# Moving the next unit's norms and the second layer's residual sum into the projection phase, and a causal mask of 64x64 triangles

## What was changed

The mask is split: a rank-one term, one more row of the selector and of its weights, masks the block of later keys and earlier queries, and four 64x64 matmuls add the two triangles after it. NRM and its transposes get a second buffer, and the norms of unit u+1 are made between the projections of unit u, one chunk for every four. In the second layer the residual sum is made for chunk n in units 3 to 6, between the weight loads, from the rows already loaded for the norm, and goes through a new DRAM tensor `xsu`; the scan phase loads its residual from there. A wait for a count that the same engine has already waited for is no longer issued.

```diff
     def wait_ge(self, name, n):
-        if n > 0:
+        if n > self.seen.get(name, 0):
+            self.seen[name] = n
             self.engine.wait_ge(self.sems[name], n)
...
-    NRM = abuf("NRM", 8 * TQ, BF16)
+    NRM = [abuf(f"NRM{i}", 8 * TQ, BF16) for i in range(2)]
...
             for hf in range(2):
-                e.matmul(pb[:, hf * 512:(hf + 1) * 512], IDB[:, :], MNB[:, :].unsqueeze(1).broadcast_to([128, 4, 128]),
-                         start=True, stop=False)
-            for hf in range(2):
-                mm = e.matmul(pb[:, hf * 512:(hf + 1) * 512], NEGS[0:108, c0:c0 + 128],
-                              R[0:108, (2 * b + hf) * 512:(2 * b + hf + 1) * 512], start=False, stop=True)
+                e.matmul(pb[:, hf * 512:(hf + 1) * 512], NEGS[0:109, c0:c0 + 128],
+                         R[0:109, (2 * b + hf) * 512:(2 * b + hf + 1) * 512], start=True, stop=False,
+                         skip_group_check=True)
+
+            for r0 in (0, 64):
+                for hf in range(2):
+                    o0 = (r0 + 64 * hf) % 128
+                    out = pb[o0:o0 + 64, hf * 512:(hf + 1) * 512].rearrange("p (h i) -> p h i", i=128)
+                    mm = e.matmul(out[:, :, o0:o0 + 64], IDB[r0:r0 + 64, r0:r0 + 64],
+                                  MNB[r0:r0 + 64, :].unsqueeze(1).broadcast_to([64, 4, 64]), start=False, stop=True,
+                                  skip_group_check=True)
...
                 proj(dbank(("z", u, i))[:, :], gi, 1, 128).then_inc(s["z_mm"], 1)
+                if i % 4 == 3 and u + 1 < NU:
+                    norm_t(C + 4 + i // 4)
...
-                if C + 4 < NCH:
-                    norm_t(C + 4)
...
+            def n_step(i):
+
+                n = C + 4 + i // 4
+                if u + 1 == NU:
+                    return
+                if i % 4 == 0:
+                    n_stat(n)
+                if i % 4 == 1:
+                    n_bias(n)
+                if i % 4 == 2:
+                    xn(n)
+
             x_evict(0)
+            n_step(0)
...
+                if u + 1 < NU:
+                    if i % 4 == 1:
+                        n_rms(C + 4 + i // 4)
+                    if i % 4 == 2:
+                        n_x0(C + 4 + i // 4)
+                    if i % 4 == 3:
+                        nt_evict(C + 4 + i // 4)
...
-        def x_radd(j):
-            g_.wait_ge(f"xres_in{j % 2}", 16 * (j // 2 + 1))
-            g_.wait_ge("xu_in", 16 * (j - 15))
-            e.tensor_tensor(XRES[j % 2][:, :], XRES[j % 2][:, :], XU[:, :], ALU.add).then_inc(s["xradd"], 1)
+        def x_radd(n):
+            g_.wait_ge(*xin_sem(n))
+            g_.wait_ge("xu_in", 16 * (n - 15))
+            e.tensor_tensor(XU[:, :], XIN[n % 2][:, :], XU[:, :], ALU.add).then_inc(s["xradd"], 1)
...
                 wload(g + i)
+                if u in (3, 4, 5, 6) and i % 3 == 2:
+                    x_radd(C + 4 + (i - 5) // 3)
...
                     e.dma_start(R[r:r + 1, :], CUMP[t][:, c * 128:(c + 1) * 128]).then_inc(s["r_in"], 16)
-            if u == 0:
-                x0_store(4)
+
+            for n in range(C + 4, C + 8 if u + 1 < NU else C + 4):
+                if n < 16:
+                    x0_store(n)
+                else:
+                    xu_load(n)
+                    xsu_store(n)
+                if n + 2 < NCH:
+                    n_load(n + 2)
```

More of the change, by code:

```diff
@@ L87, in _prep_inputs @@
     g["identb"] = np.eye(128, dtype=bf)
-    mneg = np.where(np.arange(128)[:, None] > np.arange(128)[None, :], MNEG, 0.0)
-    g["mneg"] = mneg.astype(bf)
+    tri = np.where(np.arange(64)[:, None] > np.arange(64)[None, :], MNEG, 0.0)
+    g["mneg"] = np.concatenate([tri, tri]).astype(bf)
+    half = np.arange(128) // 64
+    g["mrow_t"] = np.tile(np.where(half == 0, MNEG, 0.0), H).reshape(1, H * 128).astype(bf)
+    g["mrow_s"] = np.tile(half, 4).reshape(1, TQ).astype(bf)
     sel = np.zeros((96, H, 128), np.float32)
@@ L100, in _prep_inputs @@
     return [dict(g, u=np.ascontiguousarray(u[c])) for c in range(NCORES)]
-SEMS = """const_in const2_in nwb_in xin_in0 xin_in1 xin2_in0 xin2_in1 x0_out0 x0_out1 x02_out0 x02_out1 xres_in0 xres_in1 x_out0 x_out1 xu_in r_in lnt_out ln2t_in
+SEMS = """const_in const2_in nwb_in xin_in0 xin_in1 xin2_in0 xin2_in1 x0_out0 x0_out1 x02_out0 x02_out1 xres_in0 xres_in1 x_out0 x_out1 xu_in xsu_out r_in lnt_out ln2t_in
 wr_in0 wr_in1 wr_in2 wr_in3 outw_in0 outw_in1 outw_in2 outw_in3 wh_in0 wh_in1 wh_in2 wh_in3 x1t_in0 x1t_in1 x1t_in2 x1t_in3
@@ L117, in __init__ @@
     def __init__(self, engine, sems):
-        self.engine, self.sems = engine, sems
+        self.engine, self.sems, self.seen = engine, sems, {}
     def wait_ge(self, name, n):
-        if n > 0:
+        if n > self.seen.get(name, 0):
+            self.seen[name] = n
             self.engine.wait_ge(self.sems[name], n)
@@ L137, in build_program @@
     din("ffw", [88, 128, 4096]); din("s3", [1, DM])
-    din("identb", [128, 128], BF16); din("mneg", [128, 128], BF16)
+    din("identb", [128, 128], BF16); din("mneg", [128, 64], BF16); din("mrow_t", [1, H * 128], BF16); din("mrow_s", [1, TQ], BF16)
     din("sel", [96, H * 128], BF16); din("cpat", [12, TQ], BF16)
@@ L142, in build_program @@
     x1s = nc.dram_tensor("x1s", [T, DM], F32)
+    xsu = nc.dram_tensor("xsu", [T, DM], F32)
     ln2d = nc.dram_tensor("ln2d", [2, 128, 8 * TF], BF16)
@@ L150, in build_program @@
     ID2 = sbuf("ID2", 64, BF16)
-    MNB = sbuf("MNB", 128, BF16)
+    MNB = sbuf("MNB", 64, BF16)
     ONES = sbuf("ONES", 1, BF16)
@@ L200, in build_program @@
     OUTW = abuf("OUTW", 16 * DM, BF16)
+    XIN = [abuf(f"XIN{i}", DM, F32) for i in range(2)]
+    XU = abuf("XU", DM, F32)
+    XN2 = abuf("XN2", DM, BF16)
     XRES = [abuf(f"XRES{i}", DM, F32) for i in range(2)]
-    XIN = [abuf(f"XIN{i}", DM, F32) for i in range(2)]
-    XN2 = abuf("XN2", DM, BF16)
-    XU = abuf("XU", DM, F32)
     attn.close()
@@ L320, in proj @@
                 mm = e.matmul(out, WR[:, g % 4 * 2048 + k * 256 + half * 128:g % 4 * 2048 + k * 256 + half * 128 + m],
-                              NRM[:, k * TQ:(k + 1) * TQ], start=(k == 0), stop=(k == 7))
+                              NRM[g // 17 % 2][:, k * TQ:(k + 1) * TQ], start=(k == 0), stop=(k == 7))
             return mm
@@ L330, in j0 @@
             if C == 0:
-                g_.wait_ge("const2_in", 16 * 3)
+                g_.wait_ge("const2_in", 16 * 5)
             e.transpose(pb[:, 256:288].bitcast(BF16), BSB[0:64, c0:c0 + 128], IDB[0:64, 0:64])
@@ L718, in o_evict @@
             g_.wait_ge("rstd", j + 1)
-            if j < 16:
-                g_.wait_ge(f"xres_in{j % 2}", 16 * (j // 2 + 1))
-            else:
-                g_.wait_ge("xradd", j - 15)
+            g_.wait_ge(f"xres_in{j % 2}", 16 * (j // 2 + 1))
             e.scalar_tensor_tensor(x, dbank(("o", j, hf))[:, :], RG[:, j % 2:j % 2 + 1], x,
@@ L770, in phase1 @@
             x_evict(1)
+            n_step(1)
             g_.wait_ge("dta", u + 1)
@@ L785, in phase1 @@
             e.tensor_copy(CUMP[1], CUM[:, :]).then_inc(s["dtc"], 1)
+            x_evict(3)
+            n_step(2)
             g_.wait_ge("dtc", 6 * u + 4)
@@ L793, in phase1 @@
             e.tensor_tensor(NEGS[64:96, :], DTV[:, :], MIDT, ALU.subtract).then_inc(s["negs"], 1)
-            for i in range(3, 16):
+            for i in range(4, 16):
                 x_evict(i)
-                if u == 0 and i == 14:
-                    n_stat(4)
+                n_step(i)
                 if i == 13:
@@ L801, in phase1 @@
             gmul(C, 0)
-            if u == 0:
-                n_bias(4)
             gmul(C, 1)
@@ L830, in phase2 @@
                     n2_bias(C - 2)
-                if C + 4 < NCH:
-                    xn(C + 4)
                 if c:
@@ L838, in phase2 @@
                     xt_evict(C + 1, 0)
-                if C + 5 < NCH:
-                    n_stat(C + 5)
                 if C % 16 == 0:
@@ L851, in phase2 @@
                     outw_scale(u // 4, 1)
-                if C + 5 < NCH:
-                    n_bias(C + 5)
                 if nxt:
@@ L952, in nt_evict @@
             tt = n % 4
-            nrm = NRM[:, :].rearrange("p (k t) -> p k t", t=TQ)[:, :, tt * 128:(tt + 1) * 128]
+            nrm = NRM[n // 4 % 2][:, :].rearrange("p (k t) -> p k t", t=TQ)[:, :, tt * 128:(tt + 1) * 128]
             e.copy(nrm, dbank(("nt", n))[:, :].bitcast(BF16).rearrange("p (k t) -> p k t", t=128)).then_inc(s["nt_ev"], 1)
@@ L1042, in phase1 @@
             cv(15)
-            if u == 0:
-                n_rms(4)
             if u and u != 4:
@@ L1054, in phase1 @@
             dd_exp(C + 1)
-            if u == 0:
-                n_x0(4)
         def phase2(u):
@@ L1076, in phase2 @@
                     ea_exp(C + 1, 2)
-                if C + 4 < NCH:
-                    nt_evict(C + 4)
                 if nxt:
                     cc_exp(C + 1, 0)
-                if C + 5 < NCH:
```

(33 more changed lines are left out.)

## The program it belongs to

```python
x = x + mamba(layernorm(x))         # two pre-norm SSD blocks, each with its own residual
x = x + ffn(layernorm(x))           # 1024 -> 4096 -> 4096 -> 4096 -> 1024, not changed here

def mamba(x):
    for i in range(2):
        x = x + block(rmsnorm(x, norm_w[i]), ...)
    return x

def block(u, ...):
    z, xBC, dt = split(u @ in_w.T)               # 1024 -> 2048 + 2176 + 32
    xBC = silu(causal_conv4(xBC)); dt = softplus(dt + dt_bias)
    # per head: cum = cumsum(dt * A); L[i, j] = exp(cum[i] - cum[j]) where i >= j, else 0
    y = (C @ B.T * L) @ (x * dt) + exp(cum) * (C @ state) + D * x
    y = y * silu(z); y = y * rsqrt(mean(y * y) + eps) * rms_w
    return y @ out_w.T
```

## Where the time went without the edit

| what | before |
|---|---|
| time, median of 3 | 4220.52 us (3978.31 to 4235.71) |
| the profiled execution: time, span | 3849.06 us, 3847.5 us |
| TensorE busy, share of the span | 3641.6 us, 95% |
| VectorE, ScalarE, GpSimd busy | 880.6, 871.4, 430.5 us |
| weight tile of the projections (WR), issue to landing, median | 6.2 us |

### Profiler output for the unedited kernel

How to read it: one execution, slowest core, us unless ns; L and a number is a source line. 1 busy time by engine, 2 the same in 40 slices (tenths; PEclk the granted TensorE clock), 3 DMA queues, 4 the chain that set the end, 5 groups by cost and what they waited for, 6 DMA issues and landing times.

```text
span 3847.5 us, 52468 instructions; the slowest of 8 cores (3834.4 to 3847.5 us)
## 1 busy us (share of the span) xinstructions
PE 3641.6 (95%) x20152; PEld 1686.6 (44%) x20504; DVE 880.6 (23%) x1543; ACT 871.4 (23%) x1367; POOL 430.5 (11%) x477
## 2 busy tenths in 40 slices
PE   7799998979889899999999999999999999999998
PEld 3344444444444444444444444444444444444443
DVE  4646446474745532100000000012210000000002
ACT  3545444344444431100000000001110000000000
POOL 3212213231222200000000000000000000000000
PEclk9899999989999999999999999999999999999999
DMA  8564462736454645655555555556444444444444
GB/s 173 125 117 115 101 128 72 142 108 112 109 103 102 130 94 77 108 78 76 77 76 76 76 76 76 75 107 121 77 77 77 75 76 75 76 76 77 77 72 113
DMA packets 96504, 363.36 MB, mean 94 GB/s; under 512 B 29852, under 2 KB 29992, under 8 KB 72360
## 3 DMA queue, kind: packets, MB, share of 16 engines
q0 software_dynamic: 46080, 264.26, 44.2%
q1 hardware_dynamic: 50184, 95.71, 7.6%
HBM read 585.64 MB, written 37.75 MB: 162 GB/s over the span
## 4 chain that ended last, share of the span: by engine, by line
PE 83%; DVE 7%; issue 5%; ACT 4%; DMA 2%; DVEq 0%; ACTq 0%; SPq 0%
PE EP L584 23%; PE DB L584 11%; PE YB L584 11%; PE YB L320 6%; PE DB L320 6%; PE EP L562 6%; PE DB L430 4%; PE YB L562 3%; PE DB L562 3%; PE EP L603 3%; ACT EG L991 2%; PE EP L459 1%; DVE G L700 1%; DVE CH L684 1%; PE YB L603 1%
## 5 line engine op out<-in xcount | busy, mean ns | idle before, releaser
L917 DVE TENSOR_TENSOR YM<-EP,S3B 128x512 f32<-128x512 f32 x16 | 11.0, 690 | 1942.7 <-PE EP L603 1942.4
L584 PE MATMUL EP<-GBUF,WH 128*128 128x512 bf16 x2007 | 442.5, 379 | 2.2
L584 PE MATMUL EP<-ABUF,WH 128*128 128x512 bf16 x2006 | 442.1, 379 | 2.2
L1265 POOL DMA_DIRECT2D WH<-ffw x172 | 90.8, 528 | 2323.8 <-PE EP L584 837.0
L584 PEld LDWEIGHTS EP<-ABUF,WH 128*128 128x128 bf16 x2048 | 200.7, 98 | 241.3
L584 PEld LDWEIGHTS EP<-GBUF,WH 128*128 128x128 bf16 x2048 | 200.7, 98 | 241.3
L430 PE MATMUL DB<-OUTW,G 128*128 128x512 bf16 x963 | 250.4, 419 | 36.0 <-DVE XT L690 16.6
L320 PE MATMUL YB<-NRM,WR 128*128 128x512 bf16 x993 | 239.0, 380 | 2.7 <-issue 1.6
L320 PE MATMUL DB<-NRM,WR 128*128 128x512 bf16 x997 | 239.3, 379 | 1.4
L562 PE MATMUL EP<-LN2T,WH 128*128 128x512 bf16 x1004 | 224.9, 379 | 1.1
L584 PE MATMUL DB<-GBUF,WH 128*128 128x512 bf16 x1004 | 222.6, 379 | 1.1
(11 more groups left out here) (164 smaller groups left out, 3753.4 us busy)
## 6 DMA issues: line engine op xcount, KB each, us to landing
WH<-ffw POOLq DMA_DIRECT2D x176, 1024.0 KB, 10.6
WR<-inw POOLq DMA_DIRECT2D x136, 512.0 KB, 6.2
XRES<-xs SPq DMA_DIRECT2D x32, 512.0 KB, 4.7
xs<-XRES SPq DMA_DIRECT2D x18, 512.0 KB, 2.8
OUTW<-outw POOLq DMA_DIRECT2D x8, 1024.0 KB, 20.1
XIN<-xs SPq DMA_DIRECT2D x16, 512.0 KB, 3.5
XU<-u SPq DMA_DIRECT2D x16, 512.0 KB, 4.5
x1s<-XRES SPq DMA_DIRECT2D x16, 512.0 KB, 2.8
```

The source lines that it names most:

```text
L584: mm = e.matmul(BANK[b0 + nh], wt[:, k * 128:(k + 1) * 128], src[:, k * TF + nh * 512:k * TF + nh * 512 + 512], start=(k == 0), stop=(k == ...
L1265: e.dma_start(WH[n % 4][:, :], dr["ffw"].ap()[n % 88]).then_inc(s[f"wh_in{n % 4}"], 16)
```

## Forecast, written ahead of the run

TensorE was taken to set the pace in the attention half, with only some 1,400 us movable. Savings of 31, 14 and 19 us made minus 64, weight stalls plus 72: net plus 8, 4228 us, range 3825 to 4275.

## Measured

New time over old: 1.0202, so slower.

The change made the kernel slower: 1.0202 times the time before, 95% interval 1.0176 to 1.0228. The medians over six runs each are 3994.44 us before and 4126.77 us changed, but both hold executions in which a die had a lower clock, and the ratio leaves these out: it compares 3846 to 3849 us with 3914 to 3942 us.

The account below looks back on a forecast made before the run.

Parts of the forecast that it names:

- the residual sum between GpSimd's weight loads in units 3 to 6: Attention half, units 3 to 6: the sum waits for its input ahead of weight loads, so TensorE stands; plus 72 us.
- The first stall of a unit: Units 3 to 6: TensorE stands about 18 us in each before the sixth projection, waiting for weights; plus 72 us.
- The later sums just keep up: Units 3 to 6, sums after the first: they hold up no weights; nothing was added for them.
- the way in which the kernel could come out slower, at 80 us: Units 3 to 6: second and fourth sums also hold weights up, about 10 us each; 80 us more, 4308 us.
- The mask, 31 us forecast: TensorE, 128 mask pairs: about 0.44 us each becomes about 0.12 us with four quadrants; 41 us, 31 counted as saved.
- shorter waits for the normalized rows: TensorE, attention half: of 32.2 us of waits, 17.8 at the kernel's start stay; 14 us saved.
- a lighter scan phase: VectorE and ScalarE do less between the gates, shortening the 40.8 us behind the exponentials and smaller waits; 19 us saved.
- no change: Whole kernel: time within 2% of before; chance 0.75.
- slower by over 2%: Whole kernel: time more than 2% above before; chance 0.17.

## Afterwards

### Why the prediction was wrong

The prediction was a wash: 64 us saved, 72 us lost, 4228 us on the scale of the first times, 0.2 per cent more. The change cost 2.0 per cent. The main cause is the one that the prediction named, the residual sum between GpSimd's weight loads in units 3 to 6: GpSimd stands in front of each sum until its input has landed (24.8 us in the first stall of unit 3), the weight loads behind it leave late, and TensorE waited 122.0 us for weights, 0 before. This loss was sized too small, and the savings set against it too large together, 64 us forecast and 42 measured. By ratios, on 3848 us for the kernel before: everything but the moved sum is worth 0.9892, that is minus 42 us; the moved sum takes the kernel from 0.9892 to 1.0202, plus 119 us.

**The first stall of a unit: right.** The row copies were expected to be issued about 29.5 us after the unit's start and the stalled projection to begin about 43.5 us after it. In unit 3 of the changed kernel the copies' issue ended at 29.0 us and the projection began at 44.9 us. The four first stalls are 18.8, 18.7, 17.8 and 17.5 us, 72.8 together, where 72 were forecast. That the size came out so close is in part luck: in unit 3 the sum was done some 2.7 us earlier than priced, counted from when the projection could have begun, and the weights then took 9.6 us to the projection where a landing of 6.2 was priced. With that first load of u asked for ahead of the wait for the cumulative sums and the row copies, and nothing else changed, the first stalls vanished, and the kernel took 1.0060 of the time before instead of 1.0202.

**"The later sums just keep up": this step failed.** All waits for weights are 122.0 us, so the later sums cost 49 us, eleven waits of 2.9 to 6.1 us. The prediction priced a load of u at the 4.5 us that it had taken in the scan phase of the kernel before and put the later sums at nothing, with no working for it. Between the projections the median landing is 12.0 us: after each sum GpSimd sends off three weight loads at once, the next u is asked for right behind them and took 12.86 us in the stretch that was read, and the weights themselves land in 8.5 us instead of 6.2. The bursts of three are not all of it: with the sums left out, and so without the bursts, the median landing of u there was still 9.0 us. The next u is loaded only when the last sum has been stored, so a late sum makes the next one late. The prediction told this as the way in which the kernel could come out slower, at 80 us, and left it out of its sum. That the queue and not the traffic makes the waits for weights is shown by leaving out only the sums, with every transfer kept: these waits disappear and the kernel takes 3792 us. The added transfers cost in another place, which the prediction did not have: in that kernel TensorE waits 21.3 us before the convolutions, because the next norm's rows land late and hold up VectorE.

**The mask, 31 us forecast: 0 measured.** Put on the kernel before by itself, it gave 1.0010 (0.9993 to 1.0027). The estimate divided sixteen convolution quadrants, which follow each other without a gap, down to 0.12 us for four. Four quadrants alone behind a full-size matmul start 0.54 us after the selector's pair, where the next full-size pair had started 0.44 us after its own, and take 0.23 us to the next work: an exponent argument with its mask takes 0.77 us instead of 0.88. The Trainium skill, in "TensorEngine Tiling (Array Packing)", Key Properties, says that changing the tiling mode drains the engine; the late start of the quadrants agrees with it. That would still have been 0.11 us in each of 128, 14 us, but with the mask alone the mean granted clock was lower too, 0.969 and 0.968 on the two dies against 0.977 and 0.976, and these 14 us did not come out at the end: the output projection's matmuls, which the mask does not touch, took 13.6 us longer. That the clock is what took the gain is likely, not shown; with the norms moved, the mask took the ratio from 0.9877 to 0.9892, within the intervals of both.

**The norms: more gain than forecast, by another way.** 14 us were expected from shorter waits for the normalized rows, 19 from a lighter scan phase. The waits grew instead, from 32.2 to 47.3 us. Of the 32.2 us not 17.8 but 23.4 belonged to the start of the kernel, with its first four chunks, so at most 9 could go. Now they are 8.7 us in unit 0 and 6.4 us each in units 1 and 2, since in the first layer the rows pass VectorE, ScalarE and VectorE again between two projections, and come up to 4.0 us too late in unit 0 and 2.1 us in the other two. From unit 3 to 6 they are about 0.5 us a unit. Yet with the norms moved and the sum and the mask left as they were, the kernel took 0.9877 of the time before, 47 us less: TensorE's 16.6 us of waits for the transposed x and 8.2 us for the residual went, and the mean clock rose from 0.977 and 0.976 on the two dies to 0.984 and 0.985. The clock's share of the gain was not measured apart, nor that of the repeated waits left out.

**The tables of ScalarE were not in the sum.** The norms' logarithms and exponentials now alternate with the projections' Silu: 100 table loads in the attention half instead of 20, 1283 ns each, 105 us more busy. The Trainium skill, "ScalarE: Activation LUTs", What ACT_TABLE_LOAD costs, gives the same 1283 ns, and a drain of about 1380 ns on top. The drain does not show in the trace of the changed kernel: an activation ends at 370.97 us, a load runs from 370.99 and the next activation starts at 372.28. With all 100 loads in place and the sum alone put back into the scan phase, the kernel is faster than before, so they do not make the loss; what they cost was not tried apart.

**The range and the chances.** The sum of plus 8 us set the weight of 0.75 on no change. With the 49 us of the later stalls in it, it would have been plus 57 us, 1.5 per cent, and slower by over 2% would have called for far more than 0.17. With the mask at nothing and the norms at 47 us as well, the terms come to plus 74 us, where 78 were measured (0.0202 of 3848). The wide range, 3825 to 4275 us, came from the spread of the first times, not from the change.

### What to carry to other kernels

Before a vector operation is put into a queue that also issues loads, follow its input back to the queue that asks for it: here a 2.3 us sum held GpSimd's queue, and with it the weight loads, for 25 us, because its input stood behind a wait for VectorE and twelve row copies in another engine's program. A load that is moved has to be priced in its new place, next to the traffic there: 4.5 us became 12. Work that leaves a stage where engines wait on each other can be worth more than its own time, while a shorter matmul on TensorE need not be worth what it saves at full clock: here 14 us by the trace were nothing in the time.

### What had not been expected of the hardware

A TensorE change that saves 0.11 us per exponent argument at full clock went with a lower granted clock in both pairs of kernels in which it was the only difference: medians of the dies of 0.977 and 0.976 against 0.969 and 0.968 on the kernel before (spans 3847.5 and 3849.9 us), and 0.984 and 0.985 against 0.977 when the norms were moved as well (spans 3797.5 and 3805.7 us). In neither pair did the time fall.
